# Order of the expert layers: the next expert's turns and first layer between the second and third layer of the present one

**Profile.** The page is one execution under the profiler, slowest core; times in us unless marked ns, Lnnn a source line. Parts: engine busy times, 40 slices in busy tenths (PEclk is TensorE's granted clock), DMA queues, the critical chain, the costliest instruction groups (busy, mean ns, idle before and its releaser), DMA issues. The chain is left out here.

```text
span 1181.3 us, 19797 instructions
## 1 busy us (share of the span) xinstructions
PE 1068.3 (90%) x6630; PEld 603.1 (51%) x6630; DVE 735.2 (62%) x1549; ACT 595.9 (50%) x1133; POOL 466.3 (39%) x692
## 2 busy tenths in 40 slices
PE   6699999999999998479999964899999998999996
PEld 3244554454454443346655532556666665455554
DVE  2867878787787783624333322767687873566756
ACT  3157667676767666013333323534444444877742
POOL 2444635444453511068788874433333410000000
PEclk9699999999999999589999996999999999999999
DMA  4521414233250411437676772021211002001001
GB/s 150 98 49 26 87 31 94 65 69 77 55 108 21 74 39 51 151 104 148 154 160 134 152 139 66 1 65 41 77 41 42 19 20 90 1 27 48 34 27 45
DMA packets 73540, 85.05 MB, mean 72 GB/s; under 512 B 12560, under 2 KB 67800, under 8 KB 73312
## 3 DMA queue, kind: packets, MB, share of 16 engines
q1 hardware_dynamic: 61088, 66.99, 21.9%
q0 software_dynamic: 12288, 16.79, 8.4%
q10 hardware_dynamic: 64, 0.02, 0.0%
HBM read 45.31 MB, written 25.21 MB: 60 GB/s over the span
## 5 line engine op out<-in xcount | busy, mean ns | idle before, releaser
L566 DVE TENSOR_REDUCE nmax<-psum 128x1 f32<-128x512 f32 (+3 forms) x352 | 215.5, 636 | 44.5 <-PE psum L790 39.6
L683 ACT ACTIVATE pT<-psum 128x512 f32<-128x512 f32 x320 | 181.1, 596 | 65.7 <-PE psum L811 35.6
L788 PE MATMUL psum<-k6T,q6T 96*128 96x512 bf16 (+3 forms) x512 | 128.3, 311 | 17.8 <-DVE nmax L566 13.5
L808 PE MATMUL psum<-q6T,k6T 99*128 99x512 bf16 x320 | 119.3, 382 | 1.1 <-ACT pT L683 0.9
L1093 POOL DMA_INDIRECT residual<-expert_y,idx_e x64 | 101.0, 1579 | 25.9 <-issue 18.0
L788 PEld LDWEIGHTS psum<-k6T,q6T 96*128 96x128 bf16 x512 | 45.9, 99 | 90.8 <-DVE nmax L566 57.8
L1612 DVE TENSOR_TENSOR l_scores<-psum,const_sb 128x512 f32<-128x512 f32 x128 | 79.5, 683 | 20.3 <-PE psum L1787 20.3
L790 PE MATMUL psum<-negs_bf,ident_bf 128*128 128x128 bf16 (+2 forms) x352 | 88.8, 252 | 0.0
L823 PE MATMUL psum<-pT,v 128*32 128x512 f32 x640 | 85.0, 604 | 0.0
L1080 POOL DMA_INDIRECT expert_tokens<-router_input,idx_e x64 | 63.0, 984 | 49.6 <-POOLq L913 30.4
L1745 PE MATMUL psum<-l_hT,l_w 128*128 128x512 f32 x128 | 63.7, 621 | 0.8 <-ACT l_plus_one L1689 0.8
(11 more groups left out here) (298 smaller groups left out, 2214.0 us busy)
## 6 DMA issues: line engine op xcount, KB each, us to landing
q6T<-q_parts SPq DMA_DIRECT2D x96, 128.0 KB, 4.4
expert_w<-in_ew SPq DMA_DIRECT2D x16, 768.0 KB
x_in<-in_x SPq DMA_DIRECT2D x8, 512.0 KB, 4.3
residual<-x SPq DMA_DIRECT2D x32, 128.0 KB, 1.9
router_input<-h SPq DMA_DIRECT2D x32, 128.0 KB, 1.8
l_x<-residual SPq DMA_DIRECT2D x8, 512.0 KB, 4.9
x_dram<-l_x SPq DMA_DIRECT2D x32, 128.0 KB, 1.7
out<-c_out SPq DMA_DIRECT2D x16, 256.0 KB, 2.1
```

What stands on the lines that cost most here:

```text
L566: dve.tensor_reduce(nmax[:, i, u * nh:(u + 1) * nh], ps_s[:, n % SR, 0:nh * (i + 1) * P].rearrange("p (h k) -> p h k", h=nh), AX_X, ALU.ma ...
L683: act.activation(pT[:, n % PR].rearrange("p h t -> p (h t)"), ps_t[:, n % TR, :], ACT.Exp, scale=HD ** -0.5).then_inc(probs, 1)
L788: pe.matmul(out[:, a, :], q6T[0:6 * HD, b % 2, u * nh + a, i * P:(i + 1) * P], k6T[0:6 * HD, b % 2, 0:w], start=a == 0, stop=False, skip_g ...
L808: last = pe.matmul(out, k6T[:, b % 2, j * P:(j + 1) * P], q6T[:, b % 2, hg * 4:hg * 4 + 4, i * P:(i + 1) * P], start=True, stop=j < i)
```

**Old kernel.**

| | before |
|---|---|
| median of 3 runs | 1186.86 us (1182.17 to 1187.29) |
| profiled execution | 1183.12 us, span 1181.3 us |
| TensorE matmul busy | 1068.3 us (90%) |
| VectorE, ScalarE, GpSimd busy | 735.2, 595.9, 466.3 us |
| TensorE busy from 510 to 560 us, 560 to 610 us | 49.31 and 50.00 of 50 us |
| GpSimd busy in the same | 36.32 and 40.37 us |
| GpSimd: 64 scatters, 64 gathers of the experts | 101.0 us (1579 ns each), 63.0 us (984 ns each) |
| the experts' first matmul, last third layer's start | 510.55 us, 701.52 us |

**Task.**

```python
def _L0_ffn_ref(x, Wg, bg, w1, b1, w2, b2, w3, b3):      # x: 8 x 512 x 256, E = 16 experts, K = 64
    ...
    probs = jax.nn.softmax(logits, axis=-2)
    pv = jnp.transpose(probs, (0, 2, 1))
    vals, idx = jax.lax.top_k(pv, K)
    tok = x[bidx, idx]
    ...
    h = jax.nn.relu(jnp.einsum('bekd,edo->beko', tok, w1) + b1b)
    h = jax.nn.relu(jnp.einsum('bekd,edo->beko', h, w2) + b2b)
    h = jnp.einsum('bekd,edo->beko', h, w3) + b3b
    out = h * vals[..., None]
    outputs = jnp.zeros((B, S, O), x.dtype).at[bidx, idx].add(out)
    return outputs
...
x = x + ga * _L0_attn_ref(h, ...)
h = _layernorm(x, axis=-1) * (1 + cb) + sb
x = x + gb * _L0_ffn_ref(h, ...)
...
x = x + ga * _L1_attn_ref(h, ...)
h = _layernorm(x, axis=-1) * (1 + cb) + sb
x = x + gb * _L1_ffn_ref(h, ...)
return x
```

**Patch.** TensorE runs the turns of expert e+1 in one piece ahead of the second layer of e, and the first layer of e+1 between the second and the third layer of e. ScalarE and VectorE drain in the same order: tokens of e+1, second layer of e, first layer of e+1, third layer of e. Waits, buffers, loads, gathers and scatters are the same instructions as before.

```diff
--- before.py
+++ after.py
@@ -1149,18 +1149,21 @@
                             if k == KC - 1:
                                 ins.then_inc(fill, 1)
 
+                def first_layer(e):
+
+                    pe.wait_ge(w_in[e % 2], e // 2 * 16 + 16)
+                    layer(e, 0, ps_1, tokT[:, e % 2], (t_act, t_dve), (l1_act, l1_dve), l1_fill)
+
                 for k in range(KC):
                     turn(0, k)
+                first_layer(0)
                 for e in range(E):
-                    pe.wait_ge(w_in[e % 2], e // 2 * 16 + 16)
-                    layer(e, 0, ps_1, tokT[:, e % 2], (t_act, t_dve), (l1_act, l1_dve), l1_fill)
-
                     if e < E - 1:
-                        turn(e + 1, 0, range(0, 2))
+                        turn(e + 1, 0)
+                        turn(e + 1, 1)
                     layer(e, 1, ps_2, h1, (l1_act, l1_dve), (l2_act, l2_dve), l2_fill)
                     if e < E - 1:
-                        turn(e + 1, 0, range(2, 4))
-                        turn(e + 1, 1)
+                        first_layer(e + 1)
 
 
                     pe.wait_ge(l2_act, e + 1)
@@ -1184,19 +1187,24 @@
                         act.wait_ge(l1_fill, KC * (e - 1))
                     act.activation(tokT[:, e % 2, 0, :], ps_t[:, 0, :], ACT.Copy).then_inc(t_act, 1)
 
-                copy_tokens(0)
-                for e in range(E):
+                def first_hidden(e):
                     act.wait_ge(l1_fill, KC * e + 1)
                     if e:
 
                         act.wait_ge(l2_fill, KC * e)
                     act.activation(h1[:, 0, :], ps_1[:, 0, :], ACT.Relu, bias=par(e, 4)).then_inc(l1_act, 1)
+
+                copy_tokens(0)
+                first_hidden(0)
+                for e in range(E):
+                    if e < E - 1:
+                        copy_tokens(e + 1)
                     act.wait_ge(l2_fill, KC * e + 1)
                     if e:
                         act.wait_ge(l3_fill, 4 * e)
                     act.activation(h2[:, 0, :], ps_2[:, 0, :], ACT.Relu, bias=par(e, 5)).then_inc(l2_act, 1)
                     if e < E - 1:
-                        copy_tokens(e + 1)
+                        first_hidden(e + 1)
                     for i in range(4):
                         act.wait_ge(l3_fill, 4 * e + (i + 1 if i % 2 else i + 2))
                         if e:
```

**Outcome.** Change in run time: +0.55%.

The changed kernel takes 1191.22 us (median of 19 runs, 1185.11 to 1196.37) against 1184.60 us (19 runs) of the kernel before: 1.0055 times the time, 95% interval 1.0043 to 1.0067, so 6.6 us slower.

A forecast was written before the change was run, and what follows sets the result against it. It took TensorE's chain of weight load, first and third layer as the bound: 529 + 14 x 12.4 + 6.9 = 709.5 against about 703.4, 6 us later. It predicted 1192 us, range 1183 to 1205.

The forecast's parts named there:

- the new order closes no gap: TensorE, expert phase: first layers start every 11.20 us with no gap, so moving its work closes none.
- the other bound: GpSimd's stream of scatters and gathers: 12.7 us per expert, slower than TensorE's 11.20 us, and not reduced by the change.
- a start 1 to 4 us later: GpSimd's scatter stream: starts later because expert 1's first layer and turns, 4.3 us, come ahead of expert 0's third layer.
- the loss by GpSimd alone: Whole kernel, with GpSimd as the bound: from 1.4 us less to 3 us more.
- 5 to 6 us for a load: Weight load after a third layer, two slots: takes 5 to 6 us, but is wanted after only 4.3 us.
- 12.4 us for a period: TensorE's time per expert: load 5.5 us plus first and third layer 6.9 us, against 11.20 us before.
- The sum: End of last third layer: 529 + 14 x 12.4 + 6.9 = 709.5, against about 703.4 before, 6 us later.
- The way to no loss that was named: Loads under 4.3 us, overlap hiding drain delays, early stream giving about 1 us: 1185 us; within half a per cent 0.46.

**Why the prediction was right.**

**Main cause.** The change puts the first layer of expert e+2 only 4.3 us behind the third layer of e, and with two slots for weights that third layer is what lets the load of e+2 begin. Load, first layer and third layer become one chain. Two executions of the changed kernel were traced, one of 1185.11 us and one of 1190.17 us, near the median. In the second the chain took 12.39 us per expert, with 11.8 us of waits for weights in the phase, where the kernel before had none. TensorE then gave its last outputs so late that GpSimd, whose scatters end the phase, waited 6.4 us for them over its last three experts (1.6 us in the kernel before). With a third slot in the changed kernel these waits vanish and the time is 0.9989 of the kernel before (0.9970 to 1.0008), while the changed kernel is at 1.0055 (1.0043 to 1.0067). The other way round, with the old order kept and each load held back until it had 4.1 us, the kernel took 1.0099 (1.0082 to 1.0115).

**No gain on TensorE.** The prediction said that the new order closes no gap, since the first layers of the kernel before were 11.20 us apart with no idle time between. This was read from one early expert and holds for the first half of the phase only. Later TensorE waited four times for tokens, 8.1 us together, and over experts 0 to 14 its third layers were 12.08 us apart. That no time was gained is right all the same. With three slots TensorE ran the early periods 11.19 us apart (third layers at 522.89 and 534.08), the same as before, then waited 5.1 us for tokens, and the time did not fall beyond its interval.

**GpSimd's bound and late start.** The prediction took the stream of scatters and gathers, 12.7 us per expert, as the other bound, and booked a start 1 to 4 us later. Measured were 3.5 and 1.9 us later in the two traces. From this start the prediction put the loss by GpSimd alone at -1.4 to 3 us, without a term that leads from the one to the other. In the kernel before, with nothing but the first scatter held back (4.3 us later in its trace), the time rose by 2.7 us by the ratio, 3.9 us by the medians, so the price was real. How much of the start belongs to the order is open: with three slots the first scatter came 0.6 us later than before, and with three slots and expert 0 in its old order 1.9 us later, in one trace each. Giving expert 0 its old order back, with two slots, left the time at 1.0044 (1.0020 to 1.0069). So no gain from an earlier start can be told there.

**The weight load.** From the bytes that moved after a third layer, less those of gathers and scatters, the prediction estimated 5 to 6 us for a load and 5.5 + 6.9 = 12.4 us for a period. First and third layer take 6.99 us (604.54 to 611.53 us in the trace near the median, the wait not counted). The measured periods of 12.03 and 12.39 us leave 5.0 and 5.4 us from the end of the third layer to the weights' use, on average; single ones took up to 6.6 us. The step stands, and the mean lies at the lower end of its range, so that the 12.4 us were met by one execution and the other was shorter. By the Trainium skill (DMA: Bandwidth & Descriptors, Anatomy of one DMA — SWDGE (gpsimd) path) one DMA takes about 2.0 us plus its bytes over 436 GB/s, a fit made for DMAs issued from GpSimd. An estimate by it for the 768 KB (0.79 MB) alone is 3.8 us, which would have been in time; the loads here are issued by SyncE and did not run alone. The same page of the Trainium skill (Issuing engines are not separate DMA queues) says that DMAs of SyncE and GpSimd run on the same 16 DMA engines and interleave. The trace agrees: in the execution of 1185.11 us the 226 GB/s of the 5.5 us around the end of a third layer and after it hold one load and the gathers and scatters beside it. No run loaded the weights without that traffic, so what share of the 5.0 to 5.4 us is due to it is not shown.

**The sum.** The prediction had expert 0's third layer end near 529 us, 26.5 us after the first gather, and with 14 x 12.4 + 6.9 the last one 6 us later than before. In the trace near the median it ended after 25.3 us (522.84 + 3.45 - 500.96), and the last third layer started 5.05 us later than before (202.28 against 197.23 us after the first gather). Against the kernel before this has three parts: the third layer of expert 0 started 4.4 us later (21.88 against 17.47), 14 periods took 4.3 us more (173.43 against 169.17), and the last step took 3.6 us less (6.97 against 10.59), since the first layer of expert 15 was already done. TensorE's next phase began 6.1 us later, and the kernel takes 6.6 us more. The forecast of 1192 us was added to a median of 3 runs, 1186.86 us, and lies 5.1 us above it; over 19 runs the kernel before takes 1184.60 us. That the measured 1191.22 us lie within 1 us of 1192 is partly luck, as this base was 2.3 us too high and the forecast difference 1.5 us too small. That the 6 us of the sum are near to the 6.6 us is not, as the terms above show. The chances were close to even (0.46 for within half a per cent, 0.48 for slower), and 1.0055 lies at that border.

**What was left out.** The prediction set the two streams side by side but did not say where they meet. While GpSimd has gathers to do, its 12.7 us per expert hide a period of 12.4 us. After the last gather it needs 7.5 us per expert, and only there does TensorE's lateness show: waits of 1.41 and 4.98 us for outputs. The shortest of the changed kernel's executions, with 12.03 us (no more than the 12.08 us of the kernel before), had no such waits. Its last scatter came 3.6 us later than before, which is its late start of 3.5 us. The way to no loss that was named (loads under 4.3 us) did happen for single experts, such as the one whose first layer began at 641.24 us in that trace without a wait, but not for most.

**What to carry to other kernels.**

Moving a consumer earlier in an order also shortens the time that its loads have, when a buffer is set free by the last use of its old content. Before reordering, write down for each such buffer the time from release to next use, and compare it with a load measured beside the other traffic; here 11.2 us became 4.3 us, against 5.0 to 5.4 us. Read a period from several places of a phase: one early expert showed 11.20 us here, the mean was 12.08 us. And where two engines share a phase, look at the last items by themselves: the one that was slower in the middle can be the faster one there, and then the lateness of the other comes out in full.

**What the runs showed of the hardware.**

At the start of the phase ScalarE and VectorE stand still for some us at a wait that the profile puts down to "remote", wherever their order has put the next instruction. In the first trace of the changed kernel, the one of 1185.11 us (waits: us, times, longest):

```profile
ACT expert_h L1205 <- remote: 7.8, 1, 7.8
DVE expert_h L1265 <- remote: 6.4, 1, 6.4
```

Both ended near 522.9 us, and TensorE's first third layer waited 1.88 us for them. In the kernel before VectorE had such a wait of 4.9 us, at its copy of expert 1's tokens. With three slots there were waits of 6.4 and 4.8 us too, and TensorE did not wait. With three slots and expert 0 in its old order TensorE waited longest, before its first third layer:

```profile
523.67 1.99 PE L1175 MATMUL psum<-expert_w,expert_h 128*128 128x256 f32 x8 [3.23 <-ACT expert_h L1208]
```

So TensorE lost from nothing to 3.2 us by it. It may be why the start of GpSimd's stream differs between traces; this, and what the wait is, was not tried.

A load of 768 KB under 140 to 145 GB/s of mean traffic (515 to 690 us in the two traces of the changed kernel) has no fixed time: in one execution the waits for weights were from 0.26 to 2.10 us long, and the mean period of two executions of one kernel differed by 0.35 us, 5 us over 14 experts. That such differences set the spread of the changed kernel (1185 to 1196 us) is not shown: the kernel before, which never waited for weights in its trace, spread by 8 us over 19 runs and by 11 us over 34.
